# Attention scores from two fp32r parts, an even and an odd head as a pair on the two row halves of the array

## The edit

Queries and keys are split into two fp32r parts instead of three bf16 ones, and three products of parts (high-high, high-low, low-high) fill 54 rows instead of 108. Even heads lie in rows 0 to 63 of the stacks and odd heads in rows 64 to 127, with the row maxima as two more rows of each half. A score block of an even and one of an odd head are issued one after the other, to the two halves of the array's rows and to two banks of PSUM. One VectorE reduction takes both blocks; in the loop both banks of A hold one pair. GpSimd's step for the third part and VectorE's rounding of the second fall away.

```diff
-QROWS = 6 * D
+NPART = 2
+TERMS = ((0, 0), (0, 1), (1, 0))
+QROWS = len(TERMS) * D
 MROW = QROWS
+HALF = 64
+NPAIR = H // 2
+assert MROW + NPART <= HALF
 FM = FF // P
 BC = FM + QKT + NG
 U = 2 * TT
 N1 = G * TT
+PG = N1 // 2
+NP = NG * PG
+MROWS = 2 * NPART * 16
+STACK = 2 * len(TERMS) * 2 * 16
...
-        QS, KS = sb("QS", [P, H, L], bf16), sb("KS", [P, H, L], bf16)
+        qs_at = nc.sbuf_base
+        QS, KS = sb("QS", [P, NPAIR, L], f32r), sb("KS", [P, NPAIR, L], f32r)
         Pr = sb("Pr", [P, 4, 2, L], f32)
         V = sb("V", [P, TT, H, 32], f32)
-        qk3 = sb("qk3", [P, QB, 3, L], bf16)
+        qk2 = sb("qk2", [P, QB - 1, NPART, L], f32r)
         FT = sb("FT", [P, 3, L], f32)
+        fq_at = nc.sbuf_base
         FQ = sb("FQ", [P, 2, L], f32)
+        qkx = nc.alloc_sbuf_tensor_at("qkx", [P, NPART, L], f32r, offset=fq_at)
...
-        A = [ctx.enter_context(nc.psum_tensor(f"A{i}", [P, L], f32)) for i in range(2)]
+        AA = ctx.enter_context(nc.psum_tensor("A", [P, 2, L], f32))
+        A = [AA[:, i, :] for i in range(2)]
         BB = [ctx.enter_context(nc.psum_tensor(f"B{i}", [P, 2, L], f32)) for i in range(2)]
-        Cb = ctx.enter_context(nc.psum_tensor("Cb", [P, L], f32))
-        Db = ctx.enter_context(nc.psum_tensor("Db", [P, L], f32))
-        CD = [Cb, Db]
+        CDB = ctx.enter_context(nc.psum_tensor("CD", [P, 2, L], f32))
+        CD = [CDB[:, i, :] for i in range(2)]
+        Cb, Db = CD
...
-        EARLY = 8
-        LATE = [[(g, n) for n in range(EARLY if g == 2 else 0, N1)] for g in (2, 3)]
-        LATE = LATE[0] + LATE[1]
-
-        EVEN = LATE[3:3 + 2 * (U - 2)]
-        LATE_AT = [LATE[:3]] + [EVEN[len(EVEN) * u // (U - 1):len(EVEN) * (u + 1) // (U - 1)] for u in range(U - 1)]
-        LAST = LATE[3 + len(EVEN):]
-        LATE_AT += [LAST[len(LAST) * u // U:len(LAST) * (u + 1) // U] for u in range(U)]
-
-        def late_bank(g, n):
-            return CD[n - EARLY - 2] if g == 2 and EARLY + 2 <= n < EARLY + 4 else None
-
-        REST = [(g, n) for g in range(3) for n in range(EARLY if g == 2 else N1)][2:]
+        EARLY = 4
+        LATE = [(g, q) for g in (2, 3) for q in range(EARLY if g == 2 else 0, PG)]
+
+        SPREAD = LATE[2:]
+        LATE_AT = [LATE[:2]] + [SPREAD[len(SPREAD) * u // 14:len(SPREAD) * (u + 1) // 14] for u in range(14)] + [[]]
+
+        def late_bank(g, q):
+            return CDB if (g, q) == (2, EARLY + 1) else AA
...
+        REST = [(g, q) for g in range(3) for q in range(EARLY if g == 2 else PG)][1:]
         MLP_P1 = [REST[len(REST) * m // FM:len(REST) * (m + 1) // FM] for m in range(FM)]
-        MLP_P1 = [u[-4:] + u[:-4] for u in MLP_P1]
+        MLP_P1 = [u[-2:] + u[:-2] for u in MLP_P1]
...
+            def part(j, r0, par):
+                return scr[j, r0:r0 + G * D, :].rearrange("(h s r) t -> s r h t", s=2, r=D)[par]
+
+            hs = slice(2 * g, 2 * g + 2)
             if read is not None:
                 sp.wait_ge(p2, read)
-            for i, (j, k) in enumerate(((0, 0), (0, 1), (0, 2), (1, 0), (1, 1), (2, 0))):
-                sp.dma_start(QS[i * D:(i + 1) * D, hs, :], part(j, q0)).then_inc(d_stk[g], 16)
-                sp.dma_start(KS[i * D:(i + 1) * D, hs, :], part(k, k0)).then_inc(d_stk[g], 16)
+            for i, (j, k) in enumerate(TERMS):
+                for par in range(2):
+                    rows = slice(HALF * par + i * D, HALF * par + (i + 1) * D)
+                    sp.dma_start(QS[rows, hs, :].bitcast(f32), part(j, q0, par)).then_inc(d_stk[g], 16)
+                    sp.dma_start(KS[rows, hs, :].bitcast(f32), part(k, k0, par)).then_inc(d_stk[g], 16)
...
-        def row_max(b, g, n, bank=None):
+        def pair_products(out, b, g, q):
+
+            h, qb = 2 * g + q // TT, q % TT
+            for par in range(2):
+                r = slice(HALF * par, HALF * par + QROWS)
+                i = nc.tensor.matmul(out[:, par, :], QS[r, h, qb * P:(qb + 1) * P], KS[r, h, :], start=True, stop=True)
+            i.then_inc(p1, 1)
+
+        def row_max(b, g, q, bank):
 
             pe = nc.tensor
-            h, qb = g * G + n // TT, n % TT
-            if n == 0:
-                pe.wait_ge(d_stk[g], 192 * (b + 1))
-            if bank is not None and g == 2:
+            if q == 0:
+                pe.wait_ge(d_stk[g], STACK * (b + 1))
+            if bank is CDB and g == 2:
                 pe.wait_ge(gl, 2 * FM * b + 1)
-            elif g == 2 and EARLY + 4 <= n < EARLY + 6:
-                pe.wait_ge(mxd, N1 * (NG * b + g) + n - 3)
-            elif n >= 2:
-                pe.wait_ge(mxd, N1 * (NG * b + g) + n - 1)
-            elif g == 0 and n == 0:
+            elif bank is CDB:
                 pe.wait_ge(osd, NG * b)
-            elif g == 0:
                 pe.wait_ge(om, NG * b)
+            elif (g, q) == (2, EARLY + 2):
+                pe.wait_ge(mxd, NP * b + PG * g + q - 1)
             else:
-                pe.wait_ge(mxd, N1 * (NG * b + g))
-            pe.matmul((A[n % 2] if bank is None else bank)[:, :], QS[0:QROWS, h, qb * P:(qb + 1) * P], KS[0:QROWS, h, :],
-                      start=True, stop=True).then_inc(p1, 1)
-
-        def row_max_pair(g, n):
-
-            pe, i = nc.tensor, N1 * g + n
-            pe.wait_ge(d_stk[g], 192)
-            if i >= 4:
-                pe.wait_ge(mxd, i - 2)
-            for k in range(2):
-                h, qb = g * G + (n + k) // TT, (n + k) % TT
-                pe.matmul(BB[i // 2 % 2][:, k, :], QS[0:QROWS, h, qb * P:(qb + 1) * P], KS[0:QROWS, h, :],
-                          start=True, stop=True).then_inc(p1, 1)
+                pe.wait_ge(mxd, NP * b + PG * g + q)
+            pair_products(bank, b, g, q)
+
+        def row_max_pair(g, q):
+
+            pe, i = nc.tensor, PG * g + q
+            pe.wait_ge(d_stk[g], STACK)
+            if i >= 2:
+                pe.wait_ge(mxd, i - 1)
+            pair_products(BB[i % 2], 0, g, q)
...
-                h = g * G + 2 * hp + j
-                i = pe.matmul(BB[u % 2][:, j, :], KS[0:MROW + 3, h, kb * P:(kb + 1) * P], QS[0:MROW + 3, h, :],
+                r, h = slice(HALF * j, HALF * j + MROW + NPART), 2 * g + hp
+                i = pe.matmul(BB[u % 2][:, j, :], KS[r, h, kb * P:(kb + 1) * P], QS[r, h, :],
                               start=True, stop=True)
             i.then_inc(p2, 1)
...
-                    first = 2 if (g, u) == (0, 0) else 1
-                    for h, n in late[0:first]:
-                        row_max(b, h, n, late_bank(h, n))
+                    for h, q in late[0:1]:
+                        row_max(b, h, q, late_bank(h, q))
...
                 units = MLP_P1[m] if m < FM and more else []
-                for g, n in units[4:]:
-                    row_max_mlp(b, g, n)
+                for g, q in units[2:]:
+                    row_max_mlp(b, g, q)
                 for half in range(2):
                     if m < FM:
                         up(b, m, half, more)
-                    for g, n in units[half:half + 1]:
-                        row_max_mlp(b, g, n)
+                for g, q in units[0:1]:
+                    row_max_mlp(b, g, q)
                 if m == ROWS_AT and more:
                     pe.wait_ge(gl, 2 * FM * b + 2 * m + 1)
                     max_rows(b + 1, 0)
                 for half in range(2):
                     if m >= 2:
                         down(b, m - 2, half)
-                    for g, n in units[2 + half:3 + half]:
-                        row_max_mlp(b, g, n)
-
-        def row_max_mlp(b, g, n):
-            if g == 0 and n == 2:
+                    if half == 0:
+                        for g, q in units[1:2]:
+                            row_max_mlp(b, g, q)
+
+        def row_max_mlp(b, g, q):
+            if (g, q) == (0, 1):
                 nc.tensor.wait_ge(t2f, 2 * b + 2)
-            elif g == 0 and n == 3:
                 nc.tensor.wait_ge(t2d, b + 1)
-            row_max(b + 1, g, n)
+            row_max(b + 1, g, q, AA)
...
-            if i >= 2:
-                dve.wait_ge(q3, QKT * b + i - 1)
-            dve.scalar_tensor_tensor(out=FQ[0:n, i % 2, :], in0=A[(i + 1) % 2][0:n, :], scalar=biasC[0:n, FM + m:FM + m + 1],
-                                     in1=qk3[0:n, k, 0, :], op0=ALU.add, op1=ALU.subtract).then_inc(qr, 1)
-            dve.wait_ge(qr, QKT * b + i + 1)
-            dve.tensor_copy(qk3[0:n, k, 1, :], FQ[0:n, i % 2, :]).then_inc(q2, 1)
-
-        def maximum(b, g, n, bank=None):
+            dve.scalar_tensor_tensor(out=QK[k][0:n, 1, :], in0=A[(i + 1) % 2][0:n, :], scalar=biasC[0:n, FM + m:FM + m + 1],
+                                     in1=QK[k][0:n, 0, :].bitcast(f32), op0=ALU.add, op1=ALU.subtract).then_inc(qr, 1)
+
+        def maximum(b, g, q, bank):
             dve = nc.vector
-            dve.wait_ge(p1, N1 * (NG * b + g) + n + 1)
-            if n == 0 and not (isinstance(b, int) and b == 0 and g < 2):
+            dve.wait_ge(p1, NP * b + PG * g + q + 1)
```

(174 more changed lines are left out.)

## The program it belongs to

```python
B, L, C = 4, 512, 288; H = 16; D = C // H; FF = 4 * C
ada = silu(c) @ W_ada + b_ada
shift_msa, scale_msa, gate_msa, shift_mlp, scale_mlp, gate_mlp = split(ada, 6)
h = layernorm(x) * (1 + scale_msa) + shift_msa
q, k, v = heads(h @ W_qkv + b_qkv)
attn = softmax(einsum('blhd,bmhd->bhlm', q * D ** -0.5, k))
x = x + gate_msa * (einsum('bhlm,bmhd->blhd', attn, v) @ W_proj + b_proj)
h = layernorm(x) * (1 + scale_mlp) + shift_mlp
x = x + gate_mlp * (gelu(h @ W_fc1 + b_fc1) @ W_fc2 + b_fc2)
```

## Where the time went without the edit

| what | value |
|---|---|
| time, median of 3 runs (lowest to highest) | 527.93 us (526.86 to 531.01) |
| span of the profiled execution | 527.5 us |
| TensorE busy | 458.8 us (87%), 2507 matmuls |
| VectorE busy | 357.5 us (68%) |
| ScalarE busy | 240.2 us (46%) |
| GpSimd busy | 125.2 us (24%) |
| DMA queue q1, share of 16 engines' span | 25.0%, 35735 packets, 36.97 MB |
| chain that ended last | PE 70%, DVE 16%, issue 5%, SPq 3% |

### Its profile

One profiled execution on the slowest core, in us unless ns is written; L12 is line 12 of the kernel. 1 busy time (PEld: TensorE's weight loads), 2 busy tenths in 40 slices (PEclk: granted clock), 3 DMA queues, 4 the chain that ended last, 5 costly groups with the idle time before them and its releaser, 6 DMA issues.

```text
span 527.5 us, 7939 instructions
## 1 busy us (share of the span) xinstructions
PE 458.8 (87%) x2507; PEld 267.1 (51%) x2507; DVE 357.5 (68%) x592; ACT 240.2 (46%) x332; POOL 125.2 (24%) x129
## 2 busy tenths in 40 slices
PE   2876779999869989999779989999779989985796
PEld 1443112446737753446637753356647743345595
DVE  4997887664788786754878786745887786216623
ACT  1221117875143257874233267874233357860533
POOL 1545004244030004243031004333121022200300
PEclk9888559999979999999979999999989999998999
DMA  8975521012550023002550022012540030000001
GB/s 250 240 204 161 146 68 48 2 33 66 157 152 0 3 64 96 2 29 77 164 133 0 1 80 78 1 50 73 166 114 1 0 112 3 1 1 0 1 1 46
DMA packets 35756, 37.23 MB, mean 71 GB/s; under 512 B 4574, under 2 KB 33875, under 8 KB 35735
## 3 DMA queue, kind: packets, MB, share of 16 engines
q1 hardware_dynamic: 35735, 36.97, 25.0%
HBM read 27.26 MB, written 9.45 MB: 70 GB/s over the span
## 4 chain that ended last, share of the span: by engine, by line
PE 70%; DVE 16%; issue 5%; SPq 3%; ACT 2%; DMA 2%; POOL 1%; DVEq 0%; ACTq 0%
PE Cb L452 11%; PE B L651 10%; PE B L438 10%; PE A L408 9%; PE A L342 7%; DVE mx L926 3%; PE Db L630 3%; PE B L492 3%; PE Cb L630 3%; DVE mx L933 3%; PE Db L465 2%; DVE hMR L906 2%; DVE B L964 2%; DMA QS<-in_w_fc 2%; PE B L419 2%
## 5 line engine op out<-in xcount | busy, mean ns | idle before, releaser
L926 DVE TENSOR_REDUCE mx<-A 128x1 f32<-128x512 f32 x202 | 134.4, 688 | 43.3 <-PE A L408 43.3
L763 ACT ACTIVATE Pr<-B 128x1024 f32<-128x1024 f32 x128 | 127.2, 1019 | 60.2 <-PE B L438 59.5
L408 PE MATMUL A<-KS,QS 108*128 108x512 bf16 x202 | 79.7, 408 | 6.3 <-DVE mx L926 3.8
L438 PE MATMUL B<-QS,KS 111*128 111x512 bf16 x256 | 77.5, 388 | 2.9 <-DVE x L975 2.7
L452 PE MATMUL Cb<-Pr,V 128*32 128x512 f32 x512 | 68.2, 605 | 0.2 <-ACT Pr L763 0.2
L1170 POOL TENSOR_TENSOR mres<-mres,mr 16x128 f32<-16x128 f32 x16 | 6.7, 418 | 194.1 <-ACT mres L781 194.1
L408 PEld LDWEIGHTS A<-KS,QS 108*128 108x128 bf16 x202 | 19.8, 102 | 63.8 <-DVE mx L926 42.1
L651 PE MATMUL B<-W2H,oH 128*128 128x288 f32 x144 | 50.5, 351 | 0.0
L438 PEld LDWEIGHTS B<-QS,KS 111*128 111x128 bf16 x256 | 21.7, 102 | 47.5 <-ACT Pr L763 19.5
L651 PE MATMUL B<-W2L,oH 128*128 128x288 f32 x144 | 42.5, 295 | 0.0
L651 PE MATMUL B<-W2H,oL 128*128 128x288 f32 x144 | 42.3, 294 | 0.0
(11 more groups left out here) (166 smaller groups left out, 905.1 us busy)
## 6 DMA issues: line engine op xcount, KB each, us to landing
QS<-qk_scratch SPq DMA_DIRECT2D x96, 72.0 KB
KS<-qk_scratch SPq DMA_DIRECT2D x96, 72.0 KB
qk_scratch<-qk SPq DMA_DIRECT2D x16, 378.0 KB
xs<-in_x SPq DMA_DIRECT2D x4, 576.0 KB, 3.9
x<-in_x SPq DMA_DIRECT2D x4, 576.0 KB, 4.1
out<-x SPq DMA_DIRECT2D x8, 288.0 KB, 2.2
Pr<-in_w_ada SPq DMA_DIRECT2D x6, 216.0 KB, 5.1
QS<-in_w_fc SPq DMA_DIRECT2D x1, 1296.0 KB, 10.5
```

The source lines that it names most:

```text
L408: pe.matmul((A[n % 2] if bank is None else bank)[:, :], QS[0:QROWS, h, qb * P:(qb + 1) * P], KS[0:QROWS, h, :], start=True, stop=True).the ...
L438: i = pe.matmul(BB[u % 2][:, j, :], KS[0:MROW + 3, h, kb * P:(kb + 1) * P], QS[0:MROW + 3, h, :], start=True, stop=True)
L763: act.activation(Pr[:, u % 4, :, :], BB[u % 2][:, :, :], ACT.Exp, scale=SCALE).then_inc(ex, 1)
L926: dve.tensor_reduce(mx[:, g % 2, n:n + 1], (A[n % 2] if bank is None else bank)[:, :], AX, ALU.max, negate=True).then_inc(mxd, 1)
```

## Expected

TensorE was taken to bound the kernel where the change acts. The sum was 528 - 14 (attention) + 2 (perceptron) - 1 (third part) = 515, with doubt of the drain 517 us, 8 times in 10 between 502 and 532.

## Measured

Slower: a run takes 7.0% more time than it did.

The changed kernel takes 565.84 us (median of 4 runs, 562.95 to 567.71) against 527.79 us: the ratio is 1.070, 95% interval 1.066 to 1.074. It is slower by 38 us. The granted TensorE clock, averaged over the span, fell from 0.942 to 0.886.

A forecast was written before the change was run, and what follows sets the result against it.

The forecast's parts named there:

- I count 2 us lost: Perceptron: the maxima lose their second buffer, one 1221 ns reduction replaces two of 688, the next pair waits; 2 us lost.
- case for the other side: Perceptron pairs: mode changes expose weight loads and drain, 23 us lost against 15 saved, 536 us; slower by over 1% 0.19.
- 14 us in all: Attention: paired score matmuls save 3 to 4 us per batch, 14 us in all, before exponentials, copies and maxima bound.
- Entering and leaving eat the 0.23 us: Perceptron: a pair alone between full-array matmuls loses its 0.23 us saving to entering and leaving the split array.
- 0.12 us for leaving: Split array: leaving it cost about 0.12 us, from 1.00 us until the next load for four passes of 0.22.
- fp32r at the price of bf16: Score matmuls: 512 columns of fp32r every 0.23 us against 0.22 a bf16 step, so the new type costs no stream time.
- 1 us at the start: Third part's removal: gives 1 us at the start of the kernel; in the loop it is hidden.

## Review

### Why the prediction was wrong

The forecast was 517 us, some 11 us less than before; the changed kernel took 565.8, 38 us more. The main cause of the 38 us: a pair of score blocks fills both banks of the only buffer that the first pass has in the loop, and the next pair waits until one reduction of 1.23 us has read them. TensorE's idle time before these matmuls, until a reduction ended, rose from 3.8 to 31.2 us. With the pairs put into the kernel of before, in bf16 and without any split of the array, that kernel rises from 528.9 to 561.8 us. With each reduction cut to half the keys, and nothing else, the changed kernel falls from 565.8 to 529.2 us.

That second drop is more than the wait: 4.7 us of it come before the first score matmul, where the changed kernel had lost nothing (75.2 us against 75.0). The kernel before with reductions cut in half was not run, so what shorter reductions would give it is not known. VectorE's load as such is not the cause: the changed kernel keeps it busy for 338.8 us where it was 357.5 before.

Two buffers for pairs were not tried: the other PSUM buffers hold the perceptron's own products at that time. Nor were other places for the pairs. In a perceptron step of the changed kernel pairs start at 294.55, 296.37 and 299.38 us of the span, 1.82 and 3.01 us apart, and 1.82 us is what a pair and its reduction need before the next pair. Placed evenly they would stand some 2.2 us apart, half of the 4.47 us that the step takes with short reductions; by this estimate the one buffer would do, but no run shows it. What is shown to cost the time is the pairing together with these places.

Point by point:

- "I count 2 us lost" for the perceptron, where the maxima lose their second buffer: this is the step that failed most. The prediction weighed one reduction of 1.22 us against two of 0.69 us, which is VectorE's work, and saw the wait but gave it no length. What counts is how long TensorE can go on before it needs the buffer again. Between the two pairs of a step stand six products of the perceptron's second layer, about 0.8 us (0.13 each), against a reduction of 1.23; the step grew from 4.16 to 4.84 us, and the three perceptrons by 23.7 us. The prediction's own case for the other side had 0.4 us a pair for 57 pairs, 23 us, for this wait and the change of mode together: for the perceptrons that size was right, and slower by over 1% was given a chance of 0.19.
- "14 us in all" saved in the attention: it did not come; the attentions took 10.6 us more (221.9 against 211.3). Partly this is the same wait, in the first two head groups, where maxima stand between the scores: with the reductions cut in half the attentions take 208.0 us. The rest of the error is that paired scores save next to nothing on the path: with bf16 pairs on the whole array and the same short reductions the attentions take 208.6 us. The third head group's end has no maxima and both kernels run it at full clock. Changed kernel first, then the kernel before (timeline of TensorE, from the last query and key product to the second score step):

```profile
243.83 0.40 PE L367 MATMUL A<-hAR,WqR 128*126 128x512 f32 x1
244.16 0.50 PE L460 MATMUL B<-QS,KS 56*128 56x512 f32 x2
244.59 1.07 PE L474 MATMUL CD<-Pr,V 128*32 128x512 f32 x8
245.58 0.50 PE L460 MATMUL B<-QS,KS 56*128 56x512 f32 x2
```

```profile
229.53 0.40 PE L345 MATMUL A<-hAR,WqR 128*126 128x512 f32 x1
229.76 0.61 PE L438 MATMUL B<-QS,KS 111*128 111x512 bf16 x2
230.30 1.07 PE L452 MATMUL Cb<-Pr,V 128*32 128x512 f32 x8
231.30 0.60 PE L438 MATMUL B<-QS,KS 111*128 111x512 bf16 x2
```

  The pair itself got shorter, 0.43 us until the values product instead of 0.54, but it now begins 0.33 us after the product before it instead of 0.23: 1.75 us in all against 1.77. In the kernel before, the scores shared the whole array with their neighbours, and only the values product changed the mode; now both do. Where pairs follow each other directly, running side by side does pay (changed kernel, attention of the second sequence, timeline of TensorE): 0.34 us from the first pair to the next, then 0.23 for a whole pair, where the kernel before needs 0.22 us a matmul.

```profile
219.12 0.51 PE L460 MATMUL B<-QS,KS 56*128 56x512 f32 x2
219.46 0.40 PE L417 MATMUL A<-KS,QS 54*128 54x512 f32 x2
219.69 0.41 PE L460 MATMUL B<-QS,KS 56*128 56x512 f32 x2
```

- "Entering and leaving eat the 0.23 us" in the perceptron: right in kind, too kind in size. The prediction took 0.12 us for leaving, from eight records of value products read as four passes of 0.22 us. The program issues only four products there, each recorded twice (512 records in the page for 256 issued), and no row shows how many passes they take; the 0.12 stands on that assumption. Measured in the changed kernel, the next whole-array matmul starts 0.43 us after a pair, against 0.23 us from one whole-array matmul to the next. With short reductions a step with two pairs takes 4.47 us on the halves and 4.24 us in bf16 on the whole array, so a pair on the halves loses at least 0.12 us net of what it saves; the 4.24 still holds about 0.15 us of wait. The Trainium skill says in "TensorEngine Tiling (Array Packing)", Key Properties, that a change of tiling mode drains the engine. The traces agree, with the 0.43 against 0.23 us. The same page of the Trainium skill warns, under PSUM Bottleneck, that packing speeds up the products but not the evacuation of PSUM. The trace agrees: the reduction of 1.23 us on the chain is that evacuation.
- fp32r at the price of bf16, 0.23 us for 512 columns: right, by the step of the fp32r matmuls in both traces. It is not where the time went.
- The third part's removal, "1 us at the start": nothing is to be seen of it, the first score matmul came at 75.2 us against 75.0.
- What the prediction did not reckon with: the clock. The last perceptron holds no maxima and the same matmuls in both kernels, and took 40.0 us instead of 37.5. Its first stretches, kernel before and then changed kernel (columns: us, busy time of PE, PEld, DVE, ACT, POOL, then granted clock):

```profile
490.03:510.00 19.97, 17.17 (x92) 14.41 (x93) 8.74 (x9) 9.90 (x15) 4.36 (x2) 1.00 0.01 1
```

```profile
525.89:545.00 19.11, 16.45 (x72) 13.46 (x73) 7.84 (x8) 8.62 (x13) 4.36 (x2) 0.81 0.01 1
```

  The same matmuls ran there at a granted clock of 0.81 instead of 1.00, with the same instructions on every engine. How much of the other 36 us comes by the clock was not separated. An estimate, from 13 runs of the kernel before: the two at a mean clock of 0.948 took 526.4 and 526.8 us, the two at 0.908 took 531.8 and 530.5, so 0.040 goes with 4.5 us, and the fall from 0.942 to 0.886 in the changed kernel would go with some 6 of the 38 us.

### What to carry to other kernels

When a change makes two results share a buffer that used to alternate, ask how much other work the producer has between two uses of it, and compare that with the reader's whole time plus the producer's latency; the reader's total busy time says nothing about it. If the pause is too short in one place and long in another, try moving the uses apart before adding a buffer (not tried here). Running small products side by side on parts of the array paid here only next to others in the same mode (0.23 us a pair): a lone pair between whole-array matmuls gave back more than it saved, and a lone matmul on a half cost about twice a whole one (0.43 against 0.23 us to the next start). Undo such a change in its parts before judging it, since the parts do not add up: going back to single blocks on the halves was slower (594.1 us) than the kernel before (527.8) and the changed kernel (565.8).

### What the runs showed of the hardware that was not expected

The granted clock can stay at its lower level while the records show TensorE busy without a gap. With both matmuls of every pair on the same half of the rows, it was 0.50 from 250 to 290 us of the span with 20.0 of 20 us busy in each stretch; with single first-pass blocks on the halves it was 0.50 from 310 to 320 us with 10.0 of 10 us busy, and 0.98 in the next 10 us. In both cases the engine was working through matmuls on one half of its rows between the others. What releases the clock was not isolated.
